# Four store slots, another layout of the queries in DRAM, earlier first loads, and a score unit moved behind a projection

**Profile.** The page is one execution under the profiler, slowest core; times in us unless marked ns, Lnnn a source line. Parts: engine busy times, 40 slices in busy tenths (PEclk is TensorE's granted clock), DMA queues, the critical chain, the costliest instruction groups (busy, mean ns, idle before and its releaser), DMA issues.

```text
span 590.6 us, 16861 instructions
## 1 busy us (share of the span) xinstructions
PE 521.6 (88%) x4700; PEld 330.9 (56%) x4700; DVE 418.5 (71%) x1116; ACT 365.2 (62%) x786; POOL 379.9 (64%) x852
## 2 busy tenths in 40 slices
PE   3998888244999999999999999999999999999995
PEld 2554444122566666666666666666666666666663
DVE  6788786134677777777777777777777777777762
ACT  1566565232566677676677766676776667777652
POOL 1566766151576777677776667776767777667753
PEclk9999999775999999999999999999999999999998
DMA  7598889997697987979798979899898979893211
GB/s 218 163 262 265 238 253 187 158 212 119 88 129 115 121 129 106 139 117 140 105 139 108 149 119 139 119 113 126 106 144 113 138 103 140 118 157 72 59 31 37
DMA packets 145921, 81.09 MB, mean 137 GB/s; under 512 B 101818, under 2 KB 142560, under 8 KB 142816
## 3 DMA queue, kind: packets, MB, share of 16 engines
q1 hardware_dynamic: 145888, 80.69, 85.2%
HBM read 56.12 MB, written 23.76 MB: 135 GB/s over the span
## 4 chain that ended last, share of the span: by engine, by line
PE 66%; DVE 11%; DMA 8%; SPq 5%; issue 4%; POOL 3%; ACT 2%; POOLq 0%; ACTq 0%
PE bank L479 11%; PE qbank L583 11%; PE pvbank L515 10%; DVE mx L765 9%; PE qbank L564 8%; PE bank L498 7%; PE pvbank L523 7%; DMA k_scratch<-kp 6%; PE bank L504 4%; PE qbank L409 3%; PE qbank L550 2%; POOL qp L828 2%; SPq L293 1%; SPq L326 1%; PE bank L432 1%
## 5 line engine op out<-in xcount | busy, mean ns | idle before, releaser
L765 DVE TENSOR_REDUCE mx<-bank 128x3 f32<-128x432 f32 (+1 forms) x384 | 193.8, 546 | 9.9 <-PE bank L479 7.8
L641 ACT ACTIVATE pm<-bank 128x512 f32<-128x512 f32 x256 | 152.8, 598 | 21.9 <-PE bank L498 16.1
L479 PE MATMUL bank<-kg,qs 113*128 113x144 bf16 x1024 | 130.3, 231 | 25.9 <-DVE mx L765 25.4
L479 PEld LDWEIGHTS bank<-kg,qs 113*128 113x128 bf16 x1024 | 79.2, 98 | 77.9 <-DVE mx L765 38.9
L657 ACT COPY x2T<-qbank 128x256 f32<-128x256 f32 x64 | 23.8, 372 | 110.5 <-PE qbank L550 110.5
L772 DVE STREAM_TRANSPOSE ot<-pvbank 128x512 f32<-128x512 f32 x64 | 45.9, 717 | 57.2 <-PE pvbank L523 57.2
L498 PE MATMUL bank<-qs,kg 116*128 116x256 bf16 x512 | 78.2, 274 | 5.9 <-DMA qs<-mt 5.7
L888 POOL TENSOR_TENSOR ob<-yl,x2b 128x256 f32<-128x256 f32 x64 | 46.5, 726 | 51.6 <-ACT yl L668 51.6
L583 PE MATMUL qbank<-wf,onT 128*128 128x256 f32 x256 | 70.6, 398 | 1.9 <-ACT onT L673 1.9
L515 PE MATMUL pvbank<-pm,vm 128*32 128x256 f32 x1024 | 69.3, 388 | 1.3 <-issue 1.3
L564 PE MATMUL qbank<-wcen,x2T 128*128 128x256 f32 x256 | 69.3, 393 | 0.9 <-ACT x2T L657 0.9
(11 more groups left out here) (76 smaller groups left out, 851.0 us busy)
## 6 DMA issues: line engine op xcount, KB each, us to landing
qin<-q_scratch SPq DMA_DIRECT2D x96, 256.0 KB, 6.0
q_scratch<-qp SPq DMA_DIRECT2D x16, 768.0 KB
vm<-v_scratch SPq DMA_DIRECT2D x64, 144.0 KB, 4.5
xt<-in_x SPq DMA_DIRECT2D x16, 512.0 KB, 4.7
xr<-in_x SPq DMA_DIRECT2D x32, 256.0 KB, 6.7
out_y<-ob SPq DMA_DIRECT2D x32, 256.0 KB, 2.9
kt<-k_scratch SPq DMA_DIRECT2D x96, 24.0 KB
k_scratch<-kp SPq DMA_DIRECT2D x16, 96.0 KB
```

The source lines that it names most:

```text
L479: mm = pe.matmul(tile[:, (i - first) * GWIN:(i - first + 1) * GWIN], qs[0:KMASK, u % RING, g, 8 * hp:8 * hp + 8].rearrange("k h q -> k (h ...
L641: act.activation(pm[:, par, 2 * j:2 * j + 2].rearrange("p g c -> p (g c)"), tile[:, :], ACT.Exp, scale=SCALE).then_inc(s_ex, 1)
L765: dve.tensor_reduce(mx[:, u % 2, first:past], sbank[j % 2][:, 0:(past - first) * GWIN].rearrange("p (k c) -> p k c", c=GWIN), AX.X, ALU.ma ...
```

**Starting point.**

| What | Before |
|---|---|
| time, median of 3 runs | 591.0 us |
| profiled execution: its own time | 592.35 us |
| profiled execution: span | 590.6 us |
| TensorE busy | 521.6 us (88%) |
| VectorE busy | 418.5 us (71%) |
| ScalarE busy | 365.2 us (62%) |
| GpSimd busy | 379.9 us (64%) |
| DMA packets | 145921, of them 101818 under 512 B |
| moved | 81.09 MB, mean 137 GB/s |

**Computes.**

```python
def attn(x):                                    # x is layernormed first
    q = (x @ Wq.T).reshape(b, t, 16, 16)
    k, v = x @ Wk.T, x @ Wv.T                   # one head of 16
    logits = jnp.einsum('btnh,bsh->bnts', q, k) * 0.25
    masked = jnp.where(abs(pos[:, None] - pos[None, :]) <= 64, logits, -1e30)
    out = jnp.einsum('bnts,bsh->btnh', softmax(masked), v)
    return out.reshape(b, t, 256) @ Wf.T + bf

x = x + attn(layernorm(x))
h = layernorm(x)
x = x + h @ W.T + b + h @ (up_aux @ (lora_up @ (lora_down @ down_aux))).T
```

**Modification.** Queries, keys and values of the first stage are stored from four slots instead of two. The scratch of the queries has the part and chunk index inside the partition index, so that a partition's store is one run of 6 KB in place of six of 1 KB, and a read takes runs of 2 KB in place of 8 KB; the columns of the query weight are ordered accordingly. The loads of the queries of tiles 0 and 1, and of their keys, are issued in steps 10 to 15 of the first stage. In the second stage TensorE's transposes of the normalized output stand ahead of score unit 3, and the projection ahead of score unit 5.

```diff
+SLOTS = 4
...
-    q_scr = nc.dram_tensor("q_scratch", (TILES, PARTS * FC, P, TILE), BF16, kind="Internal").ap()
+    q_scr = nc.dram_tensor("q_scratch", (TILES, P, PARTS * FC, TILE), BF16, kind="Internal").ap()
...
-        qp = sb("qp", [P, 2, PARTS, FC, TILE], BF16)
+        qp = sb("qp", [P, SLOTS, PARTS, FC, TILE], BF16)
-        kp = sb("kp", [P, 2, PARTS, P], BF16)
+        kp = sb("kp", [P, SLOTS, PARTS, P], BF16)
-        vn = sb("vn", [P, 2, TJ, VW])
+        vn = sb("vn", [P, SLOTS, TJ, VW])
...
-                    sp.dma_start(q_scr[bass.ds(pj, 1)].rearrange("o m p t -> p (o m) t"),
-                                 qp[:, par].rearrange("p a c t -> p (a c) t")).then_inc(s_stq[par], 16)
+                    sp.dma_start(q_scr[bass.ds(pj, 1)].rearrange("o p m t -> p (o m t)"),
+                                 qp[:, u].rearrange("p a c t -> p (a c t)")).then_inc(s_stq[u], 16)
...
-                            qin[row:row + HD, par].rearrange("d (c h) t -> d c (h t)", c=FC).bitcast(BF16),
-                            q_scr[bass.ds(t, 1), part * FC:(part + 1) * FC].rearrange(
-                                "o c (d h) t -> d (o c) (h t)", d=HD)).then_inc(s_qin, 16)
+                            qin[row:row + HD, par].rearrange("d (h c) t -> d h (c t)", c=FC).bitcast(BF16),
+                            q_scr[bass.ds(t, 1), :, part * FC:(part + 1) * FC].rearrange(
+                                "o (d h) c t -> d (o h) (c t)", d=HD)).then_inc(s_qin, 16)
...
+            def first_tiles(s):
+
+                if s == 10:
+                    sp.wait_ge(s_halo, 16 * 4)
+                    for i in range(3):
+                        sp.wait_ge(s_stq[i], 16 * S_DMAS)
+                t = (s - 10) // 3
+                if 10 <= s < 16:
+                    q_load(t, t, (s - 10) % 3 * 2, (s - 10) % 3 * 2 + 2)
+                if s in (12, 14):
+                    k_load(t, t)
+
+            for s in range(-2, TILES):
+                p1(s, s % SLOTS)
...
+                first_tiles(s)
+            loads(0, 0)
+            for i in range(2):
+                sp.wait_ge(s_stv[i], 16)
+            loads(1, 1)
+            p1(TILES, 0)
             sp.wait_ge(s_mask, 16 * len(masks))
-            for par in range(2):
-                sp.wait_ge(s_stq[par], 16 * S_DMAS * 2)
-                sp.wait_ge(s_stv[par], 16 * 2)
-            q_load(0, 0, 0, Q_DMAS)
-            k_load(0, 0)
-            for n in range(-1, 3):
-                p1(TILES - 3 + n, (n + 1) % 2)
-                if n < 2:
-                    loads(n + 1, n + 1)
-            p1(TILES, 0)
-            stores(2, 2)
+            step(2, 2)
             step(3, 3)
...
                 st(3)
-                s(3)
                 if there(b, BLOCKS):
                     wait(pe, s_on, b + 1)
...
                         mm = pe.transpose(trbank[:, k * P:(k + 1) * P], on[:, k], idf[:])
                     mm.then_inc(s_ntp, 1)
+                s(3)
                 s(4)
-                s(5)
                 if there(b, BLOCKS):
                     wait(pe, s_onT, b + 1)
                     wait(pe, s_yl, b)
                     for k in range(FC):
                         mm = pe.matmul(dbank[:, 0:WIDTH], onT[:, k], wf[:, k], start=(k == 0), stop=(k == FC - 1))
                     mm.then_inc(s_wf, 1)
+                s(5)
                 st(4)
...
-                    wait(act, s_stq[par], S_DMAS * 16 * (pj // 2))
+                    wait(act, s_stq[u], S_DMAS * 16 * (pj // SLOTS))
...
-    wq = np.asarray(L0_attn_Wq).T.reshape(WIDTH, FC, 8, HD).transpose(0, 1, 3, 2).reshape(WIDTH, WIDTH)
+    wq = np.asarray(L0_attn_Wq).T.reshape(WIDTH, HEADS // FC, FC, HD).transpose(0, 2, 3, 1).reshape(WIDTH, WIDTH)
```

More of the change, by code:

```diff
@@ L185, in build @@
         s_kvs, s_k1, s_kr, s_k2, s_k3, s_vn = (sem(n) for n in ("s_kvs", "s_k1", "s_kr", "s_k2", "s_k3", "s_vn"))
-        s_stq = [sem(f"s_stq{i}") for i in range(2)]
-        s_stv = [sem(f"s_stv{i}") for i in range(2)]
+        s_stq = [sem(f"s_stq{i}") for i in range(SLOTS)]
+        s_stv = [sem(f"s_stv{i}") for i in range(SLOTS)]
         s_qin, s_qs, s_k, s_kc = sem("s_qin"), sem("s_qs"), sem("s_k"), sem("s_kc")
@@ L224, in p1_loop @@
         def p1_loop(engine, step, setup):
-            for s in range(-2, 4):
-                step(s, s % 2)
+            for s in range(-2, SLOTS):
+                step(s, s % SLOTS)
                 if 0 <= s < 4:
                     setup(s)
[L230 to L234, removed]
+            with engine.Fori(1, TILES // SLOTS - 1) as i:
+                for u in range(SLOTS):
+                    step(SLOTS * i + u, u)
+            for s in range(TILES - SLOTS, TILES - 2):
+                step(s, s % SLOTS)
         def between(p1, p2, hand_over=lambda n: None):
-            p1(TILES - 2, 0)
+            p1(TILES - 2, SLOTS - 2)
             hand_over(-1)
-            p1(TILES - 1, 1)
+            p1(TILES - 1, SLOTS - 1)
             hand_over(0)
@@ L280, in halos, with p1 @@
                                  zero[0:WINDOW, 0:BATCH * VW]).then_inc(s_halo, 16)
-            def p1(s, par):
-                ld, pj, vt = s + 4, s, s - 1
+            def p1(s, u):
+                ld, pj, vt, sv = s + 4, s, s - 1, (u - 1) % SLOTS
                 if there(ld, TILES):
                     wait(sp, s_xn, ld - 1)
-                    load_x(ld, par)
+                    load_x(ld, u % 2)
                 if there(pj, TILES):
                     wait(sp, s_q3, FC * (pj + 1))
-                    sp.dma_start(q_scr[bass.ds(pj, 1)].rearrange("o m p t -> p (o m) t"),
-                                 qp[:, par].rearrange("p a c t -> p (a c) t")).then_inc(s_stq[par], 16)
+                    sp.dma_start(q_scr[bass.ds(pj, 1)].rearrange("o p m t -> p (o m t)"),
+                                 qp[:, u].rearrange("p a c t -> p (a c t)")).then_inc(s_stq[u], 16)
                     wait(sp, s_k3, pj + 1)
@@ L293, in p1 @@
                     sp.dma_start(k_scr[:, bass.ds(at, TJ)].rearrange("r j a t -> j r (a t)"),
-                                 kp[:, par].rearrange("p a t -> p (a t)")).then_inc(s_stq[par], 16)
+                                 kp[:, u].rearrange("p a t -> p (a t)")).then_inc(s_stq[u], 16)
                 if there(vt, TILES):
@@ L298, in p1 @@
                     sp.dma_start(v_scr[bass.ds(at, TILE), :].rearrange("(j p) c -> p j c", p=P),
-                                 vn[:, 1 - par]).then_inc(s_stv[1 - par], 16)
+                                 vn[:, sv]).then_inc(s_stv[sv], 16)
             Q_ROWS = ((0, 0), (HD, 0), (2 * HD, 0), (3 * HD, 1), (4 * HD, 1), (5 * HD, 2))
@@ L333, in loads @@
                 t, par = n // BPT + 1, (u // BPT + 1) % 2
-                if u % BPT < 3:
+                later = not isinstance(n, int) or n >= BPT
+                if u % BPT < 3 and later:
                     q_load(t, par, 2 * (u % BPT), 2 * (u % BPT) + 2)
-                if u % BPT == 1:
+                if u % BPT == 1 and later:
                     k_load(t, par)
@@ L346, in loads @@
                     wait(sp, s_x2, xb_ - XRING + 2)
-                    sp.dma_start(xr[:, u:u + 2], x[bass.ds(xb_ * P, 2 * P), :].rearrange(
-                        "(i p) f -> p i f", p=P)).then_inc(s_xin[u // 2], 16)
+                    sp.dma_start(xr[:, u % XRING:u % XRING + 2], x[bass.ds(xb_ * P, 2 * P), :].rearrange(
+                        "(i p) f -> p i f", p=P)).then_inc(s_xin[u % XRING // 2], 16)
             def stores(n, u):
@@ L365, in step @@
                 loads(n, u)
-            for s in range(-2, 4):
-                p1(s, s % 2)
+            def first_tiles(s):
[10 more added lines that the diff above has]
+                p1(s, s % SLOTS)
                 if s == -2:
                     halos()
-                if s >= 1:
+                if 1 <= s < 4:
                     for dst, src in masks[RING * (s - 1):RING * s]:
                         sp.dma_start(dst, src).then_inc(s_mask, 16)
[L374 to L378, removed]
-            sp.wait_ge(s_mask, 16 * len(masks))
-            for par in range(2):
-                sp.wait_ge(s_stq[par], 16 * S_DMAS * 2)
-                sp.wait_ge(s_stv[par], 16 * 2)
-            q_load(0, 0, 0, Q_DMAS)
-            k_load(0, 0)
-            for n in range(-1, 3):
-                p1(TILES - 3 + n, (n + 1) % 2)
-                if n < 2:
-                    loads(n + 1, n + 1)
-            p1(TILES, 0)
-            stores(2, 2)
+                first_tiles(s)
[4 more added lines that the diff above has]
+            p1(TILES, 0)
+            sp.wait_ge(s_mask, 16 * len(masks))
+            step(2, 2)
             step(3, 3)
-            for par in range(2):
-                sp.wait_ge(s_stq[par], S_DMAS * 16 * TILES // 2)
-                sp.wait_ge(s_stv[par], 16 * TILES // 2)
+            for i in range(SLOTS):
+                sp.wait_ge(s_stq[i], 16 * S_DMAS * TILES // SLOTS)
```

(43 more changed lines are left out.)

**After the run.** Run time went down by 3.1%.

The changed kernel takes 572.47 us, the median of 4 runs (571.9 to 575.25), against 590.86 us before in the same comparison: 18.4 us less, a ratio of 0.9693 with a 95% interval of 0.9656 to 0.973. The profiled execution spans 570.1 us (its own time 571.9 us).

What follows compares the result with a forecast made beforehand. TensorE was taken to bound both stages, held up between them. From 591 us, 23 us for the first stage and hand-over and 12 us for the second stage were subtracted, giving 556 us, 8 times in 10 between 541 and 574.

Steps and rivals of the forecast that it cites:

- Four slots take the store waits off that chain: First stage: TensorE's chain of waits alternates with landing stores; four slots remove these, leaving 5.90 us a tile.
- the early loads take off the large wait: End of first stage: removes the 13.33 us lost where the first attention tile's loads meet the last stores.
- forecast near 108 us: First stage: the last query projection starts at 106.5 us, at 5.90 us a tile, and ends near 108.
- From there I count about 14 us: Between stages: first block's scores, maxima, mask transfer and exponentials; first value product at about 122 us, 26 us saved.
- 3 us of backlog: Between stages: early loads add some 3 MB to a busy queue; 3 us taken off the saving, 23 us remain.
- ScalarE, not the maximum, becomes the limit: Second stage: projection waits only for onT from ScalarE; about 0.2 us won in each of some 61 blocks, 12 us.
- Longer runs make the query stores cheaper: Query stores and reads: longer store runs are cheaper; reads cut into 2 KB runs cost nothing on the path.
- The rival of the forecast: Second stage: smaller query reads make transfers the limit, 0.8 us more per block, 617 us; slower given 0.04.

**Why the prediction was right in direction and too large in size.**

The main cause of the measured 18.4 us is twofold. With four store slots and the first loads issued earlier, the hand-over (from the first stage's last projection to the steady pace of the second stage) is over sooner: the third block's value product starts 12.6 us earlier (149.61 for 162.24 us). And TensorE's new order takes 0.15 us off each block of the second stage, 7.9 us from there to the end. Put back alone, the order cost 6.3 us; the slots and the placement of the loads, put back together, cost 9.4 us and 8.6 of the 12.6 us at the third block; the layout, put back alone, cost nothing measurable (572.09 for 572.47 us). These leave 2.7 us that no run assigns, or 4.6 us if each run is set against the kernel before in its own rounds.

- **Direction, range and time.** The forecast was 556 us, between 541 and 574; 572.47 us lies inside, near the upper end. 35 us were forecast and 18.4 us came.
- **"Four slots take the store waits off that chain, and the early loads take off the large wait."** Right, as the chain after shows: no landing store is on it, and the wait of 13.33 us is gone. The end of the last query projection, forecast near 108 us from 5.90 us a tile, came at 100.85 + 3.70 = 104.55 us, even earlier. The 5.90 us were read from a tile that also holds a set-up product of 0.56 us, which only the first four tiles have; later tiles took about 5.4 us.
- **"From there I count about 14 us ... so the first value product comes at about 122 us: 26 us saved", less 3 us of backlog.** This is the step that failed. From the last projection to the first value product it took 135.40 - 104.55 = 30.9 us, not 14, and the forecast saving of 23 us measured 12.6 us at the third block's value product (the third product). The 30.9 us are 9.6 us until block 0's mask rows, which a transfer puts beside its queries, are ready (114.14), 9.9 us until SyncE comes to issue them (124.02), 6.9 us until they are there and TensorE goes on (130.90), and 4.5 us to the product. The middle part, a wait behind other transfers in SyncE's order, was put at 3 us, and the time to the mask rows holds the queries of the first tile, which landed only at 105.06 us.
- **What the hand-over waits for.** It is not the arithmetic. With the loads alone placed as before the change, TensorE ended its last projection at 99.71 us, even earlier, and the third product came at 153.72 us, later than with the change (149.61). With seven eighths of tile 1's query loads left out, 1.37 MB, it came at 141.00 us and the kernel took 564.02 us: the transfers ahead of the first blocks set the end of the hand-over. With tile 1's loads moved behind the first mask rows, the first value product came 11 us earlier and the third at 149.25 us, no gain; with the mask rows on a queue of their own besides, block 4's queries became the wait, and the kernel took 572.38 us. But in both of these the DMA share, the mean busy share of the 16 DMA engines, was only 0.5 to 0.74 from 108 to 120 us, as tile 1's loads stood late in SyncE's order. So it stays open whether the DMA engines' work or SyncE's order of issuing is the limit: from 105.06 to 124.02 us of the change SyncE issued without a pause.
- **"ScalarE, not the maximum, becomes the limit, so about 0.2 us of each of some 61 blocks is won: 12 us."** The mechanism was right, the size was forecast half as large again as it measured. The projection starts 0.05 us after onT ends. The block fell from 6.79 to 6.64 us, 0.15 us, and the second stage won 7.9 us. With the order put back alone, the wait of 0.26 us for the maximum and the 428.4 us from the third product to the end returned.
- **"Longer runs make the query stores cheaper and cut the reads into 2 KB runs, which I expect to cost nothing on the path."** Right that nothing is lost, but nothing is won either: the stores' 12288 packets of 1 KB are exchanged for 12288 of 2 KB in the reads, and the old layout put back alone took the same time. The rival of the forecast, reads in small pieces that hold up the second stage, did not come: a block took 6.64 us with either layout.

**What to carry to other kernels.**

Before the time between two stages is counted from the length of the computations, look at the DMA share of that stretch and at how long the issuing engine takes to come to the transfer that is waited for. Where both are busy, an earlier end of the computing stage pays only in part: 17.4 us earlier (104.55 for 121.97 us) gave 12.6 us here. Leaving 1.37 MB of loads out gained 8.4 us; two other orders of the same transfers moved the wait without shortening it, but both left the DMA engines partly idle for 12 us, so look at the share again after a reordering. In an engine's program order, an instruction that waits for a slow partner belongs behind one that is ready; the gain ends at the next engine's release, which the timeline of that engine gives in advance.

**What the runs showed that was not expected.**

At a share of about 1.0 or more the DMA engines moved very different amounts: 296 GB/s at a share of 0.96 in the stretch from 40 to 60 us of the kernel after, and 195 GB/s at 1.09 from 84 to 131 us, where reads of queries and keys stand among the stores. Which kind of transfer is the slow one was not tried.

A small transfer can be held up at its issue too, while the DMA share is high (1.14 from 124 to 131 us): the store of the last tile's values took 3.00 us to issue at 120.91 us, and that of the first mask rows 3.52 us behind it, where the mask rows of a later block took 0.72 us at 139.74 us.

In the hand-over TensorE, idle for more than half of the time, ran at a granted clock of 0.67 of full speed from 90 to 130 us; from 116 to 131 us, where it was busy for 0.98 of 15 us, it was 0.50, the lower of its two levels (1.2 GHz). The first block's value product took 1.71 us in the chain, against 0.96 us for later ones.
